# Masks of the local attention made by one 16-bit two-source instruction, with the four tiles innermost

## The chip, the cores and the metric

The kernel runs on the 8 NeuronCores of one Trainium2 chip. Each core computes two of the 16 sequences and doesn't talk to the others. The time is the device time of the slowest core, in microseconds. Each core has the engines PE (matmul), DVE (vector), ACT (scalar activations), POOL and the DMA queue SP; every engine works through its own list of instructions in order and waits on semaphores.

## The reference, cut to what matters

The input x is 16 x 512 x 128. After a layernorm it goes through a causal attention of 16 heads and, beside it, through two layers of a local transformer (8 heads of 64, windows of 64 tokens). The change lies in the local attention of a layer:

```
bq = q.reshape(b, h, w, WINDOW, d) * QK_SCALE
bk, bv = look_around(bk), look_around(bv)      # own window and the one before
sim = einsum('bhwid,bhwjd->bhwij', bq, bk)
mask = (i < j) | (i > j + WINDOW) | (j == -1)
sim = where(mask, -finfo.max, sim)
attn = softmax(sim, axis=-1)
out = einsum('bhwij,bhwjd->bhwid', attn, bv)
```

## The kernel before

The work of a core is a list of tasks, `ORDER`, read from the string `COURSE`, which was written down with the help of a small model of step lengths (`STEPS`, `played`). Every engine's program walks through the same list and emits its part of each task, so the order on each engine is fixed; tasks of the causal attention (`a_...`) and of the local layers (`f_...`) are interleaved. Eight PSUM banks are used as a ring: PE raises `filled` of a bank, the reader raises `read`.

A local layer of a sequence is done for four pairs of heads (128 columns, `j` is the head of a pair). There are 2 layers x 2 sequences x 4 pairs = 16 pairs in a run, in four stages. For one pair:

- `f_max`: PE writes the band mask (L1239) and the products of queries and keys (L1243) of both heads into two banks. DVE reduces each bank to the row maximum of each of the four tiles of 128 queries, `maxf` (L1026), then makes eight 128 x 128 bf16 tiles `below` = `keys_of` minus maximum, one `TENSOR_SCALAR` instruction for each head and tile, with the maximum as a per-partition fp32 scalar (L1034). `keys_of` holds the mask of the first tile and that of the others. DVE raises `below_ready` after each head. The first head's four instructions wait for the first reduction only, the second head's for the second.
- `f_st`: PE waits for the second `below_ready` (L1280) and for its banks, multiplies each `below` tile, as the stationary operand, by the identity (L1287), which writes mask minus maximum transposed into the bank, and adds the products of keys and queries (L1290). ACT takes Exp of both banks into `lprobs` (L862).
- `f_pv`, for each head: PE waits until both Exp of the pair have read their banks and multiplies `lprobs` by the values (L1317). DVE takes the reciprocal of the sums (L1045) and writes the normalised rows into `Of` (L1051).
- `f_ot`: PE transposes `Of` (L1178), once DVE has written both heads. PE's transposes of `x_res`, `Oa`, `qn`, `kn` and of `yT` at the very end of a sequence (task `out`, after the DVE sum of L1149) go through the same line.

`maxf` and `below` have two buffers each, for even and odd pairs. `leading` (L1184) is a view of the upper 16 bits of fp32 words, so a bf16 operand with a step of two elements; L1225 and L1243 read it. `keys_of` is loaded with the other constant tables by two DMAs from `in_tables`; the second one holds `band` and `keys_of`. In the profile, for a matmul `bank<-a,b`, b is the stationary operand, whose load is a row of PEld of its own.

Of the kernel before, what the change touches and what calls it, by code (L numbers as in the profile page):

```python
# [30 lines left out]
BF16 = mybir.dt.bfloat16  # L31
ALU = mybir.AluOpType
# [6 lines left out]
P = 128  # L39
TILES = SEQ // P  # L40
# [10 lines left out]
BLOCK = WINDOW  # L51
# [6 lines left out]
MASK_BAND = -float(2.0 ** 110)  # L58
# [358 lines left out]
def constant_tables():  # L417

    row, col = np.arange(P)[:, None], np.arange(P)[None, :]
# [7 lines left out]
    is_prior = row // BLOCK != col // BLOCK  # L427
    keys_of = np.where(np.where(is_prior, col % BLOCK < row % BLOCK, col % BLOCK > row % BLOCK), MASK_BAND, 0.0)
    keys_of = np.stack([np.where(is_prior & (row < BLOCK), MASK_BAND, keys_of), keys_of], axis=1)
    minus = np.zeros((P, P))  # L430
    minus[list(MAX_ROWS)] = -1.0
    diagonal, ahead = np.zeros((P, 2, P)), np.zeros((P, HEAD))
    for k in range(P):
        if k % HEAD:
            diagonal[k, 0, k % HEAD] = diagonal[k, 1, HEAD + k % HEAD] = MASK_ROW
        else:
# [3 lines left out]
                 keys_of=keys_of)  # L440
# [24 lines left out]
def prenorm_attention_and_local_transformer(nc, x, W_qkv, W_out, wqkv, wo, w1, w2, vectors, head_scales, rope,  # L465
                                            tables_of, out):
    ctx = ExitStack()
    with ctx:
        def sb(name, shape, dt=F32):
            return ctx.enter_context(nc.sbuf_tensor(name, shape, dt))  # L470

        def sem(name):
            return ctx.enter_context(nc.semaphore(name))
# [3 lines left out]
        def split_weights(name, columns):  # L477
# [22 lines left out]
        identb, minus_rows, diagonal, ahead, future, band, keys_of = (  # L500
            const_tables[:, TABLES[name][0]:TABLES[name][1]]
            for name in ("identb", "minus_rows", "diagonal", "ahead", "future", "band", "keys_of"))
        keys_of = keys_of.rearrange("p (s n) -> p s n", s=2)
        minus_half = sb("minus_half", [P, LHEADS])
# [42 lines left out]
        V_shifted = sb("V_shifted", [P, TILES, LHEADS, HEAD + 1])  # L547
        maxf = [sb(f"maxf{b}", [P, 2, TILES]) for b in range(2)]
        below = [sb(f"below{b}", [P, 2, TILES, P], BF16) for b in range(2)]

# [49 lines left out]
        squares_ready = Signal(sem("squares_ready"), dict(f_q="q", f_k="k"))  # L600
        below_ready = Signal(sem("below_ready"), dict(f_max=range(2)))
        rec_ready = Signal(sem("rec_ready"), dict(a_pv="r", f_pv="r"))
# [335 lines left out]
        def _(dve):  # L938
            v = nc.vector
# [29 lines left out]
            for i, task in ORDER:  # L969
# [18 lines left out]
                elif kind == "a_proj":  # L988
                    p = task[1]
# [10 lines left out]
                elif kind == "a_max":  # L1000
                    p = task[1]
# [4 lines left out]
                    j0, t0 = earlier(i, task, lambda t: t[0] == "a_neg" and t[1] % 2 == p % 2)  # L1006
                    psum.wait_filled(dve, j0, t0, "m")
                    for u, parts in enumerate(MAX_USES):
                        for j in range(2):
                            psum.wait_filled(dve, i, task, (u, j))  # L1010
                            for t, at in parts:
                                n = (t + 1) * P
# [4 lines left out]
                elif kind == "f_max":  # L1017
# [4 lines left out]
                    j0, t0 = earlier(i, task, lambda t: t[0] == "f_max" and t[2] % 2 == p % 2)  # L1022
                    below_ready.wait(dve, j0, t0, 1)
                    for j in range(2):
# [6 lines left out]
                    for j in range(2):  # L1031
                        psum.wait_read(dve, i, task, (0, j))
                        for t in range(TILES):
                            ins = v.tensor_scalar(below[p % 2][:, j, t, :], keys_of[:, min(t, 1), :], maxf[p % 2][:, j, t:t + 1], None,  # L1034
                                                  ALU.subtract)
                        ins.then_inc(below_ready.sem, 1)
                elif kind in ("a_pv", "f_pv"):
# [119 lines left out]
        def _(pe):  # L1157
# [23 lines left out]
            def tile(t):  # L1181
                return slice(t * P, (t + 1) * P)
# [5 lines left out]
            for i, task in ORDER:  # L1188
# [89 lines left out]
                elif kind == "f_st":  # L1278
                    _, l, p = task
                    below_ready.wait(pe, i, ("f_max", l, p), 1)  # L1280
                    after = []
# [3 lines left out]
                    for j in range(2):  # L1285
                        for t in range(TILES):
                            mm(bank[j][:, tile(t)], below[p % 2][:, j, t, :], identb[:, :], start=(t == 0), stop=False)  # L1287
                    for b in range(BLOCKS):
# [172 lines left out]
```

## Time and profile before

| | us |
|---|---|
| median of 3 runs (lowest to highest) | 353.26 (353.11 to 353.61) |
| the profiled execution, its own time | 353.9 |
| its span on the slowest core, core 5 | 352.1 |
| spans of the eight cores | 350.0 to 352.1 |

| engine of core 5 | busy us | share of the span |
|---|---|---|
| PE | 331.9 | 94% |
| PEld (weight loads, beside PE) | 255.0 | 72% |
| DVE | 297.5 | 84% |
| ACT | 200.2 | 57% |
| POOL | 131.0 | 37% |

The span runs from the first to the last instruction of a core; the execution's own time has some 2 us around it. The granted TensorE clock of core 5 was 0.988 of full speed over the span. The busy time of PE counts an instruction from its start to its modelled end, and matmuls overlap, so that short pauses can hide in it. The eight cores do the same work on other data, and one of them, the slowest, is shown.

### The profile page before, as it was taken

How to read it: one execution, taken by the hardware profiler on the slowest of the kernel's cores; microseconds unless marked ns; L12 is line 12 of the kernel's file. 1: busy time of each engine (PE TensorE's matmuls, PEld its weight loads, DVE VectorE, ACT ScalarE, POOL GpSimd, SP SyncE). 2: the span in 40 equal slices, each digit the busy share in tenths (PEclk: the TensorE clock that was granted, in tenths of full speed). 3: DMA queues.
4: the chain of work that ended last, by engine and by line, in shares of the span. 5: the costliest groups of instructions: out<-in, count | busy, mean ns of one | idle time of the engine just before them, and what ended most of it. 6: DMA issues, size and time to landing. Idle time of an engine off the chain costs nothing.

```text
span 352.1 us, 11425 instructions; the slowest of 8 cores (350.0 to 352.1 us)
## 1 busy us (share of the span) xinstructions
PE 331.9 (94%) x4586; PEld 255.0 (72%) x4586; DVE 297.5 (84%) x821; ACT 200.2 (57%) x363; POOL 131.0 (37%) x137
## 2 busy tenths in 40 slices
PE   8779997889999999899999999999999999999993
PEld 3557866777688757776788877776888776876871
DVE  4889998998898998969987799899788998878454
ACT  3938577364557837346587844334776764543650
POOL 5166777000386880000877640001887620000100
PEclk9969999999999999999999999999999999999998
DMA  7993000000000060001000003000000022010000
GB/s 196 286 298 82 29 4 2 3 4 2 2 2 1 3 156 13 3 6 57 4 0 3 3 17 93 5 2 2 2 0 6 3 43 65 17 50 2 2 2 30
DMA packets 5443, 13.15 MB, mean 37 GB/s; under 512 B 784, under 2 KB 1424, under 8 KB 5136
## 3 DMA queue, kind: packets, MB, share of 16 engines
q1 hardware_dynamic: 5392, 12.43, 13.1%
q8 instruction: 37, 0.61, 0.7%
q14 instruction: 14, 0.11, 0.1%
HBM read 8.18 MB, written 0.52 MB: 25 GB/s over the span
## 4 chain that ended last, share of the span: by engine, by line
PE 63%; DVE 24%; issue 5%; POOL 3%; DMA 2%; SPq 1%; ACT 1%; DVEq 0%; POOLq 0%; ACTq 0%
PE bank L1171 7%; PE bank L1302 7%; PE bank L1270 7%; PE bank L1178 7%; PE bank L1173 6%; PE bank L1172 6%; DVE bank L1013 3%; DVE below L1034 3%; PE bank L1364 3%; PE bank L1317 3%; PE bank L1290 3%; PE bank L1265 2%; DMA Lqkv_raw<-in_wqkv 2%; PE bank L1402 2%; DVE maxf L1026 2%
## 5 line engine op out<-in xcount | busy, mean ns | idle before, releaser
L778 POOL TENSOR_SCALAR ssc<-ss 128x8 f32<-128x8 f32 x32 | 12.7, 398 | 142.4 <-DVE ss L1079 141.8
L1013 DVE CUSTOM_DVE_ANT_0 bank<-bank,const_tables 128x128 f32<-128x128 f32 (+3 forms) x128 | 58.4, 531 | 1.4 <-PE bank L1225 1.4
L780 POOL TENSOR_TENSOR rnorm<-ssc,minus_half 128x8 f32<-128x8 f32 x32 | 53.9, 1684 | 2.7
L855 ACT ACTIVATE probs<-bank 128x512 f32<-128x512 f32 (+1 forms) x96 | 43.1, 537 | 7.1 <-PE bank L1274 6.8
L1270 PE MATMUL bank<-of_pair 64*128 64x384 f32 (+3 forms) x384 | 43.9, 347 | 0.0
L1302 PEld LDWEIGHTS bank<-Va,probs 128*64 128x64 f32 x1280 | 39.2, 138 | 4.7 <-issue 4.2
L1302 PE MATMUL bank<-Va,probs 128*64 128x65 f32 x1280 | 42.2, 224 | 0.0
L862 ACT ACTIVATE lprobs<-bank 128x512 f32<-128x512 f32 x32 | 17.4, 595 | 37.7 <-PE bank L1290 37.5
L1270 PEld LDWEIGHTS bank<-of_pair 64*128 64x128 f32 x384 | 30.8, 187 | 1.1
L892 ACT ACTIVATE scratch<-bank 128x512 f32<-128x512 f32 x32 | 19.4, 607 | 16.9 <-PE bank L1173 11.4
L1171 PE MATMUL bank<-Lqkv_hi,shifted_hi 128*128 128x512 f32 x48 | 23.4, 488 | 4.4 <-DVE Lqkv_lo L975 4.3
L1072 DVE TENSOR_TENSOR scratch<-bank,rope_t 128x512 f32<-128x512 f32 x32 | 22.0, 688 | 4.7 <-ACT scratch L892 2.2
L993 DVE SCALAR_TENSOR_TENSOR of_pair<-bank,vecs,of_pair 128x512 fp32r<-128x512 f32 x32 | 22.5, 746 | 2.1 <-ACT of_pair L833 2.0
L833 ACT ACTIVATE of_pair<-bank,vecs 128x512 fp32r<-128x512 f32 x32 | 20.9, 698 | 4.7 <-PE bank L1173 4.3
L1026 DVE TENSOR_REDUCE maxf<-bank 128x4 f32<-128x512 f32 x32 | 20.5, 683 | 2.4 <-PE bank L1243 2.3
L1034 DVE TENSOR_SCALAR below<-const_tables,maxf 128x128 bf16<-128x128 bf16 x128 | 22.2, 250 | 0.1
L1075 DVE TENSOR_TENSOR scratch<-bank,rope_t 128x512 f32<-128x512 f32 x32 | 21.8, 683 | 0.0
L1079 DVE TENSOR_REDUCE ss<-scratch 128x8 f32<-128x512 f32 x32 | 21.7, 677 | 0.0
L785 POOL TENSOR_TENSOR scratch<-scratch 128x512 f32<-128x512 f32 x16 | 20.9, 1304 | 0.0
L770 POOL TENSOR_TENSOR lrstd<-lvar,minus_half 128x4 f32<-128x4 f32 x4 | 4.1, 1017 | 43.2 <-DVE lvar L1095 43.2
L1173 PE MATMUL bank<-Lqkv_lo,shifted_hi 128*128 128x512 f32 x48 | 19.2, 400 | 0.0
L1172 PE MATMUL bank<-Lqkv_hi,shifted_lo 128*128 128x512 f32 x48 | 19.1, 398 | 0.0
(147 smaller groups left out, 850.2 us busy)
## 6 DMA issues: line engine op xcount, KB each, us to landing
V_shifted<-Vf SPq DMA_DIRECT2D x4, 520.0 KB, 4.7
V_shifted<-Vf SPq DMA_DIRECT2D x4, 390.0 KB, 6.5
Wqkv_raw<-in_W_qkv SPq DMA_DIRECT2D x6, 256.0 KB, 8.0
Lqkv_raw<-in_wqkv SPq DMA_DIRECT2D x6, 256.0 KB, 9.7
x_res<-in_x SPq DMA_DIRECT2D x4, 256.0 KB, 3.1
rope_t<-in_rope SPq DMA_DIRECT2D x2, 512.0 KB, 6.9
Lw_raw<-in_w SPq DMA_DIRECT2D x2, 341.0 KB, 10.5
Wout_raw<-in_W_out SPq DMA_DIRECT2D x2, 256.0 KB, 8.5
```

The lines of the kernel that those rows point to most:

```text
L780: g.tensor_tensor(rnorm[s][:, :], ssc[:, :], minus_half[:, :], ALU.pow).then_inc(rnorm_ready.sem, 1)
L855: psum.raise_read(a.activation(probs[j][:, at:at + n], psum.bank(i, task, (u, j))[:, 0:n], ACT.Exp, scale=float(HEAD) ** -0.5), i, task, ( ...
L993: psum.raise_read(v.scalar_tensor_tensor(flat[1][:, :], psum.bank(i, task, m)[:, :], bqkv[:, c:c + 1], flat[0][:, :].bitcast(F32), ALU.add ...
L1013: ins = v.tensor_tensor_reduce(psum.bank(i, task, (u, j))[:, at:at + n], psum.bank(i, task, (u, j))[:, at:at + n], future[:, SEQ - n:SEQ], ...
L1026: psum.raise_read(v.tensor_reduce(maxf[p % 2][:, j, :], tiles_of(psum.bank(i, task, (0, j))[:, :]), AX.X, ALU.max), i, task, (0, j))
L1034: ins = v.tensor_scalar(below[p % 2][:, j, t, :], keys_of[:, min(t, 1), :], maxf[p % 2][:, j, t:t + 1], None, ALU.subtract)
L1171: mm(dst, left[0], right[0], start=True, stop=False)
L1172: mm(dst, left[1], right[0], start=False, stop=False)
L1173: return mm(dst, left[0], right[1], start=False, stop=True)
L1178: ins = nc.tensor.transpose(bank[:, t * P:(t + 1) * P], src(t), ident[:, :])
L1270: mm(bank[j][:, at:at + SEQ - k * P], K[of_k][HALF[j], tile(k)], Q[of_q][HALF[j], k * P:SEQ], start=False, stop=False)
L1302: ins = mm(bank[part, t * (HEAD + 1):(t + 1) * (HEAD + 1)], probs[j][:, at + part.start:at + part.stop], Va[p // 2 % 2][:, k, 2 * (p % 2) ...
```

## The change

The table `keys_of` grows from two masks to four, one for each tile, with the tile as the innermost index. The maxima are written as bf16 instead of fp32. `below` gets the order head, key, tile instead of head, tile, key. The eight `TENSOR_SCALAR` instructions of a pair become one `TENSOR_TENSOR` over 2 x 128 x 4 elements for each partition, which subtracts the maxima (repeated along the keys) from the table (repeated along the heads). It waits for both reductions, and `below_ready` is raised once for a pair. PE reads the weights of a tile as `below[p % 2][:, j, :, t]`, every fourth element, a step of 8 bytes.

```diff
@@ constant_tables
-    keys_of = np.stack([np.where(is_prior & (row < BLOCK), MASK_BAND, keys_of), keys_of], axis=1)
+    keys_of = np.stack([np.where(is_prior & (row < BLOCK), MASK_BAND, keys_of)] + [keys_of] * (TILES - 1), axis=2)
@@ tiles
-        keys_of = keys_of.rearrange("p (s n) -> p s n", s=2)
+        keys_of = keys_of.rearrange("p (n t) -> p n t", t=TILES)
...
-        maxf = [sb(f"maxf{b}", [P, 2, TILES]) for b in range(2)]
-        below = [sb(f"below{b}", [P, 2, TILES, P], BF16) for b in range(2)]
+        maxf = [sb(f"maxf{b}", [P, 2, TILES], BF16) for b in range(2)]
+        below = [sb(f"below{b}", [P, 2, P, TILES], BF16) for b in range(2)]
...
-        below_ready = Signal(sem("below_ready"), dict(f_max=range(2)))
+        below_ready = Signal(sem("below_ready"), dict(f_max="b"))
@@ DVE, f_max
-                    below_ready.wait(dve, j0, t0, 1)
+                    below_ready.wait(dve, j0, t0, "b")
...
                     for j in range(2):
                         psum.wait_read(dve, i, task, (0, j))
-                        for t in range(TILES):
-                            ins = v.tensor_scalar(below[p % 2][:, j, t, :], keys_of[:, min(t, 1), :], maxf[p % 2][:, j, t:t + 1], None,
-                                                  ALU.subtract)
-                        ins.then_inc(below_ready.sem, 1)
+                    v.tensor_tensor(below[p % 2][:, :, :, :], keys_of.unsqueeze(1).broadcast_to([P, 2, P, TILES]),
+                                    maxf[p % 2][:, :, :].unsqueeze(2).broadcast_to([P, 2, P, TILES]), ALU.subtract).then_inc(below_ready.sem, 1)
@@ PE, f_st
-                    below_ready.wait(pe, i, ("f_max", l, p), 1)
+                    below_ready.wait(pe, i, ("f_max", l, p), "b")
...
-                            mm(bank[j][:, tile(t)], below[p % 2][:, j, t, :], identb[:, :], start=(t == 0), stop=False)
+                            mm(bank[j][:, tile(t)], below[p % 2][:, j, :, t], identb[:, :], start=(t == 0), stop=False)
```

## Rows read from the trace of the kernel before

**Rows 1.** Busy us by engine, summed over windows 61:78, 133:150, 208:230, 288:305.

```profile
sum 73.00, PE 68.50 PEld 55.16 DVE 66.48 ACT 33.93 POOL 0.00; mean PE 17.13 PEld 13.79 DVE 16.62 ACT 8.48 POOL 0.00
```

**Rows 2.** Who waited for L1034's masks: us in total, times.

```profile
  PEld bank L1287: 0.2, 1
```

**Rows 3.** Timeline of DVE, 69 to 73: start us, us, instruction, [idle before].

```profile
69.40 1.28 DVE L1026 TENSOR_REDUCE maxf<-bank 128x4 f32<-128x512 f32 x2
70.60 1.39 DVE L1034 TENSOR_SCALAR below<-const_tables,maxf 128x128 bf16<-128x128 bf16 x8
71.89 0.18 DVE L1045 RECIPROCAL rec_f<-bank 128x4 f32<-128x4 f32 x1
72.11 0.42 DVE L1051 TENSOR_TENSOR Of<-bank,rec_f 128x256 f32<-128x256 f32 x1
```

**Rows 4.** DVE groups by line and shape: count, busy us, mean ns, idle before.

```profile
L1034 DVE TENSOR_SCALAR below<-const_tables,maxf 128x128 bf16<-128x128 bf16 x128 | 22.2, 250 | 0.1
...
L1051 DVE TENSOR_TENSOR Of<-bank,rec_f 128x256 f32<-128x256 f32 x32 | 13.6, 425 | 2.2
...
L1085 DVE TENSOR_TENSOR scratch<-scratch 128x512 f32<-128x512 f32 x16 | 10.9, 684 | 0.0
```

**Rows 5.** Weight loads and matmuls: groups by line and shape, then two timeline rows.

```profile
L1287 PE MATMUL bank<-const_tables,below 128*128 128x128 bf16 x128 | 9.9, 220 | 0.5 <-DVE Of L1051 0.5
...
L1287 PEld LDWEIGHTS bank<-const_tables,below 128*128 128x128 bf16 x128 | 7.4, 97 | 3.2 <-issue 2.1 <-DVE below L1034 0.2
...
L1178 PEld LDWEIGHTS bank<-ident,Of 128*128 128x128 f32 x64 | 7.1, 140 | 5.2 <-DVE Of L1051 3.9 <-issue 0.5
...
L1225 PEld LDWEIGHTS bank<-of_pair 64*128 64x128 bf16 x128 | 4.6, 96 | 3.6 <-ACT probs L855 1.4 <-issue 1.2
...
70.78 0.62 PE L1287 MATMUL bank<-const_tables,below 128*128 128x128 bf16 x8
...
95.23 0.18 PEld L1274 LDWEIGHTS bank<-const_tables 64*128 64x128 bf16 x8
```

**Rows 6.** Timeline of PE: the five stalls A, B, C, D, E, in order.

```profile
73.26 0.65 PE L1178 MATMUL bank<-ident,Of 128*128 128x128 f32 x4 [0.42 <-DVE Of L1051]
...
77.06 0.65 PE L1178 MATMUL bank<-ident,Of 128*128 128x128 f32 x4 [0.48 <-DVE Of L1051]
...
145.91 0.66 PE L1178 MATMUL bank<-ident,Of 128*128 128x128 f32 x4 [1.00 <-DVE Of L1051]
...
222.96 0.44 PE L1178 MATMUL bank<-ident,Of 128*128 128x128 f32 x2 [0.56 <-DVE Of L1051]
...
305.47 0.66 PE L1178 MATMUL bank<-ident,yT 128*128 128x128 f32 x4 [0.60 <-DVE yT L1149]
```

**Rows 7.** Timeline beside each stall: ACT's two Exp, then the first matmul of `f_pv`.

```profile
72.55 1.08 ACT L862 ACTIVATE lprobs<-bank 128x512 f32<-128x512 f32 x2 [3.06 <-PE bank L1290]
73.85 0.27 PE L1317 MATMUL bank<-V_shifted,lprobs 128*64 128x65 f32 x1
...
76.70 1.08 ACT L862 ACTIVATE lprobs<-bank 128x512 f32<-128x512 f32 x2 [0.83 <-PE bank L1290]
77.88 0.24 PE L1317 MATMUL bank<-V_shifted,lprobs 128*64 128x65 f32 x1 [0.17 <-issue]
...
144.61 1.08 ACT L862 ACTIVATE lprobs<-bank 128x512 f32<-128x512 f32 x2 [3.15 <-PE bank L1290]
146.49 0.27 PE L1317 MATMUL bank<-V_shifted,lprobs 128*64 128x65 f32 x1
...
222.10 1.08 ACT L862 ACTIVATE lprobs<-bank 128x512 f32<-128x512 f32 x2 [3.16 <-PE bank L1290]
223.54 0.27 PE L1317 MATMUL bank<-V_shifted,lprobs 128*64 128x65 f32 x1
...
305.00 1.09 ACT L862 ACTIVATE lprobs<-bank 128x512 f32<-128x512 f32 x2 [2.08 <-PE bank L1290]
306.93 0.27 PE L1317 MATMUL bank<-V_shifted,lprobs 128*64 128x65 f32 x1
```

**Rows 8.** DMA issues: the constants of the local layers, KB, us to landing.

```profile
const_tables<-in_tables SPq DMA_DIRECT2D x1, 224.0 KB, 10.6
```

## The prediction, made before the changed kernel was run

> **What bounds the kernel now.** I read the busy times by stage first, because the change touches only the masked local attention, which comes in four stages. Over them PE is busy 68.50 of 73.00 us, DVE 66.48, POOL not at all [rows 1]. So two engines are nearly full, and a saving on DVE counts only where PE stands still for it. The records of who waited for the masks say next that PE waited for `below` itself once, for 0.2 us [rows 2]: making the masks earlier buys nothing by itself. The timeline of DVE shows what it may buy instead: DVE works its queue in order, and behind the eight mask instructions of a pair stand the reciprocal and the product that make `Of` [rows 3]. The timeline of PE has five places in the four stages where PE was idle and DVE had worked on a mask just before: four transposes of `Of` (call them A, B, C, D) and one of `yT` (E), 0.42, 0.48, 1.00, 0.56 and 0.60 us, 3.06 us in all [rows 6]. That is all that this change can reach directly. Last I read ACT beside these places: `f_pv` needs the two Exp of `lprobs`, which run at the same moments as the stalls and may be late next [rows 7].
>
> **The slot of a pair on DVE.** Before: the first mask instruction starts at 70.60, while the second reduction still runs (69.40 + 1.28 = 70.68), since it needs only the first one's result; the next instruction of DVE starts at 71.89. The eight take 1.29 us of queue, with a duration of 1.39 [rows 3]. After: one instruction that reads both results, so it must wait for the second reduction. A dependent DVE instruction starts 0.04 after its producer's end (reciprocal 71.89 + 0.18 = 72.07, `Of` at 72.11) [rows 3], so it starts at about 70.71, 0.11 later than before: this part of the change is a cost, 16 x 0.11 = 1.8 us of DVE. The new instruction has 1024 elements per partition, 16-bit, two sources. No row shows such a form, so I bound it. One element a cycle: fp32 with 256 and 512 elements takes 425 and 684 ns [rows 4], a slope of 1.01 ns, so 1024 take 684 + 512 x 1.01 = 1.20 us. Two elements a cycle: as long as 512 at one a cycle, 0.68 us. Below that I don't go: at four a cycle it would take as long as 256 elements do at one, 0.42, and nothing here hints at it. Above, if each of the 256 runs of four elements lost one element's time, 1.20 + 0.27 = 1.47 us. I take 0.68, by the nearest row: the 16-bit mask instruction with 128 elements takes 250 ns [rows 4] against 0.18 us for the 4-element reciprocal [rows 3], (250 - 180) / 124 = 0.56 ns per element, so 16-bit data already streams faster than 1.01 here; and the innermost run of all three operands is contiguous in the new layout, which is what the layout does.
>
> The Trainium skill, VectorE: DVE Perf Modes, section What auto-detection actually checks, has a two-source operation run at two elements a cycle if every tensor is 16-bit with step 1, which also speaks for 0.68; no run here shows it yet.
>
> The next DVE instruction starts 0.10 before the end of the group (71.89 against 70.60 + 1.39) [rows 3]; kept, the slot ends at 70.71 + 0.68 - 0.10 = 71.29 instead of 71.89: 0.60 us less per pair, 16 x 0.60 = 9.6 us of DVE work. At 1.20 us it would be 0.08 less per pair, at 1.47 us 0.19 more. The reductions write 16-bit instead of fp32 maxima; they read a PSUM bank of 512 elements for 4 results, so I count no change.
>
> **What reaches the end.** At each stall the gain is the smaller of what DVE is early by and what the next late thing allows, which is `f_pv` waiting for the second Exp. Its smallest lag in these rows is at B: Exp ends at 76.70 + 1.08 = 77.78, `f_pv` starts at 77.88, 0.10 later [rows 7]. So B gains nothing, though DVE's stall goes. A: Exp ends 73.63, `f_pv` 73.85, so 0.22 - 0.10 = 0.12. C: 145.69 and 146.49, 0.80 - 0.10 = 0.70; DVE runs there without a pause through the masks of two pairs, so it is early by 0.60 to 1.2 and I take the 0.70. D: 223.18 and 223.54, 0.26. E: 306.09 and 306.93, room for 0.74, DVE gives 0.60. Sum 0.12 + 0 + 0.70 + 0.26 + 0.60 = 1.68 us. The stalls lie behind six of the sixteen pairs (C behind two). The other ten have their masks ready long before PE comes and no stall behind them: nothing. Once gained, the time stays, since PE is the fuller engine in each stage and its later waits follow its own earlier work.
>
> **The weights of TensorE.** `below` is the stationary operand; 128 loads now take every fourth element. Before, a load lasts 97 ns; the eight matmuls of a pair take 0.62 us with 220 ns for one, so loads and matmuls follow each other every (620 - 220) / 7 = 57 ns [rows 5]. A step of two is shown: L1225 loads the upper halves of fp32 words, 128 columns, in 96 ns, no more than the contiguous ones. And a load isn't at its limit at 57 ns: where the matmuls are short, eight loads of 128 columns on half the rows come in 0.18 us, (180 - 96) / 7 = 12 ns apart, so 24 ns for all rows [rows 5]. Doubled, it is still under 57. I cost it at nothing; the cover is the 128-column matmul of each load. The bound on the other side: a load like the fp32 ones, 140 ns, with all of the extra 43 ns exposed, is 128 x 43 = 5.5 us on PE. A gain is excluded, since the matmuls set the pace.
>
> **The rest.** The mask constants grow by 256 columns, 64 KB, in a transfer of 224 KB that lands in 10.6 us [rows 8] among the first loads; its first reader is the first mask stage after 60 us, and the transfers queued behind it on SP (w1, wo, w2, the second layer's weights) are read later still: nothing. One semaphore count less per pair: PE always waited for the second, so nothing.
>
> Against the profiled execution: 353.9 - 1.7 = 352.2 us. The median of the runs is 353.26, 0.6 below that execution; 353.26 - 1.7 = 351.6.
>
> **Rivals.** (1) No change. The instruction runs at one element a cycle and saves 0.08 us per pair, or the gains at C and E meet another late transfer of work. For it: no two-source 16-bit row exists, and innermost runs of only four elements with a repeated middle dimension are unusual. Against it: the rate of the 16-bit masks. It gives 0 to -0.4 us, 353.1. (2) Slower: the strided loads. The place is each `f_st` block of PE, eight loads a pair, on the way from the masks to the Exp that PE then waits for. The price is 0 to 43 ns a load; against a gain of 1.7 us it decides from 1.7 / 128 = 13 ns exposed per load, and at 43 it gives 353.26 - 1.7 + 5.5 = 357.1. For it: PE is the fuller engine and no row has a step of four. Against it: step two is free, and there is a factor of two in hand. (3) More than forecast: the wait for the Exp gives way too, or ACT also starts earlier, and the five idle times go whole, 3.06 us: 350.2. For it: all five end with a product that stands behind a mask in DVE's queue. Against it: at B the Exp ends at the same time whatever DVE does.
>
> The Trainium skill, SBUF — State Buffer, section Door 1: The DMA port swizzle, speaks against the change: SBUF is read in lines of 16 bytes, and at least two reads of a line are needed to hide its latency. With a step of four 16-bit elements a line serves two, just the least that this rule allows, where it served eight before; it makes rival 2 live but doesn't give it a price.
>
> **How the numbers follow.** Forecast with its neighbours up to rival 3 (350.2 to 352.5): 0.62. Rival 1: 0.22. Rival 2: 0.13, with all prices above 13 ns. A gain beyond 3.1 us: 0.03. What a measurement can tell from no change is about 0.2%, 0.7 us. Faster by more: 0.62 + 0.03 = 0.65; within: 0.22; slower: 0.13. The range reaches from rival 3 through rival 1 and the mild end of rival 2: 350.2 to 354.0, leaving out some 0.03 below and 0.11 above.
>
> **What would show each step.** One DVE instruction for `below`, 16 times, near 684 ns (1200: rival 1). It starts 0.04 after the second reduction ends. DVE's busy time falls by 16 x (1.39 - 0.68) = 11.4 us. The stationary loads of L1287's successor stay at 97 ns and eight of their matmuls at 0.62 us (rival 2: more in either). The stalls at C and E shrink, and A, C and D end with `f_pv` 0.10 after the Exp. If the stalls vanish and the time doesn't move, the limit was elsewhere and the step "what reaches the end" is wrong.

## The result and the profile after

| | before | after |
|---|---|---|
| median of 7 runs each, us | 353.42 | 351.94 |
| the profiled execution, us | 353.9 | 351.95 |
| its span on the slowest core, us | 352.1 (core 5) | 350.2 (core 6) |
| DVE, busy us and instructions | 297.5, 821 | 287.5, 709 |

The ratio after to before is 0.9957, with a 95% interval of 0.9945 to 0.9968: 1.5 us faster (1.1 to 1.9), where 351.6 and 1.7 us were forecast. The sum came out near; several of its terms did not.

The page of the changed kernel, span, busy times and its lines of groups that matter here (in this kernel all lines behind L1033 stand two lower than before: L1285 for L1287, L1176 for L1178, L1315 for L1317, L1049 for L1051):

```profile
span 350.2 us, 11315 instructions; the slowest of 8 cores (348.2 to 350.2 us)
PE 331.9 (95%) x4586; PEld 255.4 (73%) x4586; DVE 287.5 (82%) x709; ACT 199.8 (57%) x363; POOL 131.0 (37%) x137
```

The four windows of [rows 1] again, and the groups by line and shape of [rows 2, 4, 5], on core 6:

```profile
sum 73.00, PE 69.39 PEld 57.02 DVE 56.83 ACT 34.85 POOL 0.00; mean PE 17.35 PEld 14.25 DVE 14.21 ACT 8.71 POOL 0.00
...
L1033 DVE TENSOR_TENSOR below<-const_tables,maxf 128x1024 bf16<-128x1024 bf16 x16 | 11.1, 693 | 2.1
L1285 PE MATMUL bank<-const_tables,below 128*128 128x128 bf16 x128 | 10.1, 222 | 0.5 <-DVE Of L1049 0.5
L1285 PEld LDWEIGHTS bank<-const_tables,below 128*128 128x128 bf16 x128 | 7.9, 115 | 3.1 <-issue 2.3
L1176 PE MATMUL bank<-ident,Of 128*128 128x128 f32 x64 | 10.2, 281 | 0.2 <-DVE Of L1049 0.2
L1315 PE MATMUL bank<-V_shifted,lprobs 128*64 128x65 f32 x256 | 17.9, 223 | 2.3 <-ACT lprobs L862 1.6 <-issue 0.6
```

In the four stages DVE went from 66.5 us busy (core 5) to 56.8 (core 6), PE from 68.5 to 69.4: DVE is no longer nearly full. The last two lines tell the story of the change. Before, on core 6 too, PE stood 2.5 us ahead of the transposes of `Of` and 1.2 us ahead of the first `f_pv` matmuls (0.9 of it for the Exp); now 0.2 and 2.3 (1.6 for the Exp). The wait for DVE has in large part become a wait for ACT. The loads of the masks last 115 ns instead of 98. The two rows of the kernel before, on core 6:

```profile
L1178 PE MATMUL bank<-ident,Of 128*128 128x128 f32 x64 | 10.1, 281 | 2.5 <-DVE Of L1051 2.5
L1317 PE MATMUL bank<-V_shifted,lprobs 128*64 128x65 f32 x256 | 18.0, 224 | 1.2 <-ACT lprobs L862 0.9 <-issue 0.2
```

DVE in the stretch of [rows 3], on core 6:

```profile
68.11 1.29 DVE L1026 TENSOR_REDUCE maxf<-bank 128x4 bf16<-128x512 f32 x2 [0.43 <-PE bank L1241]
69.53 0.69 DVE L1033 TENSOR_TENSOR below<-const_tables,maxf 128x1024 bf16<-128x1024 bf16 x1
70.14 0.17 DVE L1043 RECIPROCAL rec_f<-bank 128x4 f32<-128x4 f32 x1
70.35 0.42 DVE L1049 TENSOR_TENSOR Of<-bank,rec_f 128x256 f32<-128x256 f32 x1
```

The reductions end at 68.11 + 1.29 = 69.40 and the mask instruction starts 0.13 later. Its slot is 70.14 - 69.53 = 0.61 us. From the first reduction to the reciprocal it takes 2.03 us, against 71.89 - 69.40 = 2.49 [rows 3]; the medians over the 16 pairs are 2.03 and 2.50. So a pair saves 0.47 us of DVE, where 0.60 was forecast.

The places A, C, D and E, on core 6 (B looks as A): the transposes that stood, the two Exp, the first matmul of `f_pv`:

```profile
72.03 0.66 PE L1176 MATMUL bank<-ident,Of 128*128 128x128 f32 x4
71.80 1.08 ACT L862 ACTIVATE lprobs<-bank 128x512 f32<-128x512 f32 x2 [3.07 <-PE bank L1288]
72.98 0.24 PE L1315 MATMUL bank<-V_shifted,lprobs 128*64 128x65 f32 x1 [0.30 <-issue]
...
144.15 0.66 PE L1176 MATMUL bank<-ident,Of 128*128 128x128 f32 x4 [0.22 <-DVE Of L1049]
143.63 1.09 ACT L862 ACTIVATE lprobs<-bank 128x512 f32<-128x512 f32 x2 [3.17 <-PE bank L1288]
144.82 0.24 PE L1315 MATMUL bank<-V_shifted,lprobs 128*64 128x65 f32 x1
...
220.47 1.08 ACT L862 ACTIVATE lprobs<-bank 128x512 f32<-128x512 f32 x2 [3.17 <-PE bank L1288]
221.66 0.24 PE L1315 MATMUL bank<-V_shifted,lprobs 128*64 128x65 f32 x1 [0.29 <-issue]
...
303.27 0.65 PE L1176 MATMUL bank<-ident,yT 128*128 128x128 f32 x4 [0.55 <-DVE yT L1147]
302.84 1.08 ACT L862 ACTIVATE lprobs<-bank 128x512 f32<-128x512 f32 x2 [2.10 <-PE bank L1288]
304.73 0.27 PE L1315 MATMUL bank<-V_shifted,lprobs 128*64 128x65 f32 x1
```

At A, C and D the stall ahead of the transposes is gone or down from 1.00 to 0.22, and `f_pv` starts 0.10 after the second Exp (72.98 against 72.88, 144.82 against 144.72, 221.66 against 221.55; by the rows' rounding 0.11 at D). At E nearly nothing changed: 0.55 us of stall for 0.60, and `f_pv` 0.81 after the Exp.

**A ledger of TensorE.** All the kernels here issue the same matmuls in the same order, so one can subtract the start of each matmul from its start in the kernel before and see where time is won. The startup up to 60 us differs by one to three us from core to core and run to run, whatever the kernel; from there on the cores agree mostly within 0.1 us a stretch. In the profiled runs of e2, e6, e9 and e10 some cores were granted less TensorE clock, 0.91 instead of 0.99, and took some 14 us longer, so these kernels are read from cores 2 and 3, which had 0.99, and their whole times are left aside. The table gives what TensorE gained (-) or lost (+) against the kernel before in each stretch, in us, mean of cores 2 and 3. A and B lie in the first stretch, C in the third, D in the fourth, E in the last.

| kernel | 60-90 | 90-121 | 121-178 | 178-250 | 250-290 | 290-330 | 60-330 |
|---|---|---|---|---|---|---|---|
| after | -0.03 | -0.19 | -0.59 | -0.20 | -0.25 | -0.08 | -1.35 |
| e1_keys_inner | +0.13 | -0.20 | +0.21 | -0.07 | -0.26 | +0.42 | +0.23 |
| e2_fp32_maxima | +0.15 | -0.18 | +0.16 | -0.05 | -0.26 | +0.45 | +0.27 |
| e3_contiguous_loads | -0.11 | -0.19 | -0.68 | -0.25 | -0.26 | -0.11 | -1.60 |
| e4_step_eight | +0.27 | -0.17 | -0.26 | +0.05 | -0.26 | +0.10 | -0.27 |
| e5_by_head | -0.04 | -0.19 | -0.60 | -0.21 | -0.26 | -0.54 | -1.84 |
| e6_made_twice | +0.37 | -0.17 | +0.29 | +0.03 | -0.26 | +0.17 | +0.43 |
| e7_two_Of | -0.04 | -0.20 | -0.61 | -0.23 | -0.25 | -0.43 | -1.76 |
| e8_shifted | -0.03 | -0.19 | -0.50 | -0.20 | -0.24 | -0.43 | -1.59 |
| e9_half_exp_before | -0.28 | -0.20 | +0.04 | -0.08 | -0.26 | -0.20 | -0.98 |
| e10_half_exp_after | -1.26 | -0.18 | -0.73 | -0.64 | -0.26 | -0.40 | -3.47 |
| e11_before_shifted | 0.00 | -0.18 | +0.10 | -0.04 | -0.26 | +0.11 | -0.28 |
| e12_shifted_twice | -0.04 | -0.01 | -0.62 | -0.21 | -0.26 | -0.43 | -1.56 |

In the row of the changed kernel two things stand out that the prediction didn't have: 0.19 and 0.25 us gained in stretches without one of the five places, and only 0.08 at E.

### The profile page after: what moved, and what is told of

Its sections match the earlier page's. It is cut to its first block, busy times and chain, and to the rows that moved or that the text cites. A ratio compares the mean times of both kernels' runs of the same rounds, so it can differ in the third digit from the quotient of the medians.

```text
span 350.2 us, 11315 instructions; the slowest of 8 cores (348.2 to 350.2 us)
## 1 busy us (share of the span) xinstructions
PE 331.9 (95%) x4586; PEld 255.4 (73%) x4586; DVE 287.5 (82%) x709; ACT 199.8 (57%) x363; POOL 131.0 (37%) x137
## 4 chain that ended last, share of the span: by engine, by line
PE 73%; DVE 16%; issue 4%; POOL 4%; ACT 3%; DVEq 0%; POOLq 0%; ACTq 0%
PE bank L1300 9%; PE bank L1169 8%; PE bank L1176 8%; PE bank L1268 7%; PE bank L1170 7%; PE bank L1171 7%; PE bank L1315 4%; PE bank L1288 4%; PE bank L1362 3%; DVE bank L1013 3%; PE bank L1263 2%; PE bank L1400 2%; PE bank L1223 2%; PE bank L1285 2%; PE bank L1161 2%
## 5 line engine op out<-in xcount | busy, mean ns | idle before, releaser
L1026 DVE TENSOR_REDUCE maxf<-bank 128x4 bf16<-128x512 f32 x32 | 20.6, 684 | 5.4 <-PE bank L1241 5.4
L1315 PE MATMUL bank<-V_shifted,lprobs 128*64 128x65 f32 x256 | 17.9, 223 | 2.3 <-ACT lprobs L862 1.6
L1315 PEld LDWEIGHTS bank<-V_shifted,lprobs 128*64 128x64 f32 x256 | 16.1, 138 | 4.7 <-issue 2.6
```

Of the source, the lines that this page charges most:

```text
L1315: ins = mm(bank[HALF[b % 2], t * (HEAD + 1):(t + 1) * (HEAD + 1)], lprobs[j][:, b * BLOCK:(b + 1) * BLOCK], V[:, t, 2 * p + j, :], start=T ...
```

## The experiments

**Is it the faster instruction, and who makes it fast?** Two kernels keep the single instruction and take its rate away, each in another way. In the first the keys are innermost, so the maximum is repeated along the innermost index, and TensorE reads contiguous weights:

```diff
-        below = [sb(f"below{b}", [P, 2, P, TILES], BF16) for b in range(2)]
+        below = [sb(f"below{b}", [P, 2, TILES, P], BF16) for b in range(2)]
...
-                                    maxf[p % 2][:, :, :].unsqueeze(2).broadcast_to([P, 2, P, TILES]), ALU.subtract).then_inc(below_ready.sem, 1)
+                                    maxf[p % 2][:, :, :].unsqueeze(3).broadcast_to([P, 2, TILES, P]), ALU.subtract).then_inc(below_ready.sem, 1)
...
-                            mm(bank[j][:, tile(t)], below[p % 2][:, j, :, t], identb[:, :], start=(t == 0), stop=False)
+                            mm(bank[j][:, tile(t)], below[p % 2][:, j, t, :], identb[:, :], start=(t == 0), stop=False)
```

> One two-source 16-bit instruction a pair as in the changed kernel, but with the old order head, tile, key, so the maximum is repeated along the innermost index and TensorE loads contiguous columns again. Theory (the layout is what buys the second element a cycle): the instruction takes 1.20 us instead of 0.69, from the start of the first reduction to DVE's next instruction it is 2.54 us against 2.03 (changed) and 2.50 (before), the stalls A, C, D, E come back, and the time is that of before within 0.4 us (353.0 to 353.6). The loads fall from 113 to 98 ns. Rival (16 bits alone buy it): 0.69 us, and 351.7 to 351.9.

The group lines of core 3:

```profile
L1033 DVE TENSOR_TENSOR below<-const_tables,maxf 128x1024 bf16<-128x1024 bf16 x16 | 19.6, 1226 | 2.1
L1285 PEld LDWEIGHTS bank<-const_tables,below 128*128 128x128 bf16 x128 | 7.4, 98 | 3.2 <-issue 2.4
```

1226 ns, and 2.56 us from the first reduction to the instruction behind the masks. Measured 353.61 us, ratio to before 1.0006 (0.9997 to 1.0015): the whole gain is gone. The second keeps the new layout and makes the maxima fp32 again:

```diff
-        maxf = [sb(f"maxf{b}", [P, 2, TILES], BF16) for b in range(2)]
+        maxf = [sb(f"maxf{b}", [P, 2, TILES]) for b in range(2)]
```

> The changed kernel with the maxima in fp32, as they were; the masks and constants stay 16-bit, and the layout is the new one. Theory (the instruction runs at two elements a cycle only when every operand is 16-bit and steps by one): 1.23 us for the mask instruction, 2.56 us from the first reduction to the instruction behind the masks, the stalls A, C, D and E back: 353.6 us. Rival (only the two large operands count): 0.69 us and 351.9.

The same 1226 ns, and in the ledger the same row within 0.05 us. So the small operand, eight values for each partition, is enough to lose the rate: it has to be 16-bit and must not be repeated along the innermost index. The two large operands were left as they are.

**Is it DVE's queue and nothing else?** The mask instruction is issued twice, the first time into a tile that nobody reads:

```diff
-                    v.tensor_tensor(below[p % 2][:, :, :, :], keys_of.unsqueeze(1).broadcast_to([P, 2, P, TILES]),
+                    for copy in range(2):
+                        ins = v.tensor_tensor((made_before if copy == 0 else below[p % 2])[:, :, :, :], keys_of.unsqueeze(1).broadcast_to([P, 2, P, TILES]),
```

> The changed kernel, with the mask instruction of each pair issued twice, the first time into a tile that nobody reads: what DVE saved comes back while TensorE's loads stay as in the changed kernel. Theory (the change gains through the earlier start of the product Of in DVE's queue and through nothing else): from the first reduction to the instruction behind the masks 2.03 + 0.61 = 2.64 us, 0.14 more than the 2.50 before, so A, C and D come back whole and the time is 353.3 + 0.3 (loads) + some 0.3 (A to E a little longer than before) = 353.9 us. Rival (the gain comes from something else in the change): it stays near 351.9.

The waits ahead of the transposes of `Of` come back, on core 3:

```profile
L1179 PE MATMUL bank<-ident,Of 128*128 128x128 f32 x64 | 10.1, 281 | 3.1 <-DVE Of L1052 3.1
```

In the ledger A to D lose 0.37, 0.29 and 0.03 us against before, where the changed kernel gained 0.03, 0.59 and 0.20. The two gains of 0.17 and 0.26 us in the other stretches stay, as they do in e1 and e2: they don't hang on how long the masks take. Where they come from is told below.

**What do the strided loads cost?** First none: the weights of a tile are read as contiguous columns of `below`, and since that mixes keys and tiles, all masks are set to zero, so the attention is unmasked and the output differs.

```diff
-                            mm(bank[j][:, tile(t)], below[p % 2][:, j, :, t], identb[:, :], start=(t == 0), stop=False)
+                            mm(bank[j][:, tile(t)], below[p % 2][:, j, t * (P // TILES):(t + 1) * (P // TILES), :].rearrange("p n t -> p (n t)"), identb[:, :], start=(t == 0), stop=False)
```

> The changed kernel, with TensorE loading 128 neighbouring elements of the mask tile instead of every fourth. It gets wrong masks that way, so the table of masks is all zero and the local attention isn't masked; DVE does the same work. Theory (the longer load is exposed once in each block of eight, not on every load): loads 98 ns, the eight matmuls of a block 0.40 us from first to last start instead of 0.42, 16 x 0.017 = 0.27 us less on PE, of which at most that reaches the end: 351.6 to 351.9. Rival (all 128 loads are exposed by 16 ns): 2.0 us less, 349.9.

Then a step of eight elements:

```diff
-        below = [sb(f"below{b}", [P, 2, P, TILES], BF16) for b in range(2)]
+        below = [sb(f"below{b}", [P, 2, P, 2 * TILES], BF16) for b in range(2)]
...
-                    v.tensor_tensor(below[p % 2][:, :, :, :], keys_of.unsqueeze(1).broadcast_to([P, 2, P, TILES]),
+                    v.tensor_tensor(below[p % 2][:, :, :, 0:TILES], keys_of.unsqueeze(1).broadcast_to([P, 2, P, TILES]),
```

> The tiles of masks lie eight elements apart instead of four (every other four are a gap that nobody writes or reads), so a load of TensorE takes one 16-bit element out of every 16 bytes where the changed kernel takes two. What the kernel computes stays the same. Theory (the extra time of a load comes from how many stretches of SBUF it touches, and beyond the 57 ns spacing of the matmuls it is exposed): a load of the masks rises from 113 ns, the first to the last start of a pair's eight matmuls rises from 0.42 us to about 0.8 us (spacing about 110 ns), so PE loses some 0.4 us x 16 = 6 us and the time is about 357 us. Rival (the extra 16 ns of a load is a fixed price of leaving step one or two): load 113 ns, eight matmuls 0.42 us, 351.9 us. The mask instruction of DVE stays at 0.69 us by both, since its runs of four elements stay contiguous; if it went to 1.2 us the time would be 353.3 with unchanged loads.

The loads of e3 and of e4, on core 3 each:

```profile
L1285 PEld LDWEIGHTS bank<-const_tables,below 128*128 128x128 bf16 x128 | 7.4, 97 | 3.2 <-issue 2.3
```

```profile
L1285 PEld LDWEIGHTS bank<-const_tables,below 128*128 128x128 bf16 x128 | 9.4, 149 | 3.1 <-issue 2.3
```

| step of the weights | one load, ns | first to eighth matmul start, ns | TensorE 60-330 us against e3 | median, us |
|---|---|---|---|---|
| 1 (e3) | 97 | 401 | 0 | 351.65 |
| 4 (after) | 115 | 418 | +0.25 | 351.94 |
| 8 (e4) | 149 | 483 | +1.33 | 352.90 |

The step of four costs 418 - 401 = 17 ns once a block: 16 x 17 = 0.27 us, which is the 0.25 of the ledger. The 17 ns lie between the first and the second matmul of a block, 83 ns instead of 66; from there on they still follow every 56 ns. At a step of eight the first distance is 113 ns and the others 61 to 63, and the 82 ns more a block come to 16 x 82 = 1.3 us. Both theories for e4 failed: the price isn't fixed, since 115 ns became 149, and the spacing didn't rise to some 110 ns.

The Trainium skill, SBUF — State Buffer, section Door 1: The DMA port swizzle, holds that two reads of a 16-byte line are what full bandwidth needs, and puts the step that is still free at eight bf16 elements. By either a step of four would be free; the trace shows 115 ns instead of 97 with exactly two reads a line, and the measurement decides. That a step of eight, one read a line, costs more still (149 ns) fits the first and not the second.

**Is it the Exp that caps A to D?** The Exp of the local attention is taken on half of the columns, before and after, the other half being 1.0 from the start:

```diff
-                        psum.raise_read(a.activation(lprobs[u][:, :], psum.bank(i, task, (0, u))[:, :], ACT.Exp), i, task, (0, u))
+                        psum.raise_read(a.activation(lprobs[u][:, 0:SEQ // 2], psum.bank(i, task, (0, u))[:, 0:SEQ // 2], ACT.Exp), i, task, (0, u))
...
+            for part in lprobs:
+                v.memset(part[:, :], 1.0).then_inc(spare_ready, 1)
```

> The kernel before, with the Exp of the local attention computed on the first 256 of its 512 columns alone; the other half of lprobs holds 1.0 from the start, so the output differs. Two Exp then take about 0.54 us less (two copies with 682 columns take 1.45 us against 1.08 for two Exp with 512, 1.09 ns a column). Theory (the matmuls of f_pv wait at the places where they start 0.10 after the second Exp; here those are five of sixteen, with 0.24, 0.05, 0.04, 0.05 and 0.04 us of idle TensorE ahead of them that an earlier Exp can give back): 0.4 us faster, 352.8 us; the stalls A to E ahead of the transposes stay, since DVE makes them. Rival (the Exp isn't a limit): 353.2 us.

> The same edit in the changed kernel: the Exp on half the columns, the rest of lprobs at 1.0 from the start, output differs. Theory (in the changed kernel the Exp is what caps A, B, C and D): eight matmuls of f_pv start 0.10 after the second Exp, with 0.37, 0.77 (no more than 0.54 can come of it), 0.05, 0.08, 0.04, 0.36, 0.05 and 0.04 us of idle TensorE ahead of them; they come 0.54 us earlier at most, 1.5 us in sum, so 350.4 us, and the gain of the change between this pair of kernels is about 2.4 us instead of 1.4. Rival (something else caps them, DVE or the transfers): the gain stays 1.4 us, so 351.4 us where the kernel before with half the Exp has 352.8.

Two Exp now take 0.66 us instead of 1.08. At A of e10, on core 3, and the wait of `f_pv` for ACT over the run:

```profile
69.72 0.66 ACT L863 ACTIVATE lprobs<-bank 128x256 f32<-128x256 f32 x2 [3.07 <-PE bank L1292]
69.95 0.66 PE L1180 MATMUL bank<-ident,Of 128*128 128x128 f32 x4
70.53 0.27 PE L1319 MATMUL bank<-V_shifted,lprobs 128*64 128x65 f32 x1
...
L1319 PE MATMUL bank<-V_shifted,lprobs 128*64 128x65 f32 x256 | 18.2, 224 | 0.5 <-ACT lprobs L863 0.5
```

`f_pv` follows the transposes without a pause. By the ledger the change is worth 3.47 - 0.98 = 2.49 us between this pair, all of it in the stretches of the five places (0.98, 0.77, 0.56, and 0.20 with E); in the real pair those stretches give 0.03 + 0.59 + 0.20 + 0.08 = 0.90. So the Exp does cap what DVE's time is worth: A and B gain nothing in the real kernel and nearly 1 us here. Two things in these rows aren't the Exp's doing. e9 fills `lprobs` with two DVE instructions that the kernel before doesn't have, and shows the gains of 0.20 and 0.26 us outside the five places without any part of the change; they are taken up next, with the pauses of DVE. Without them e9 gained 0.52 us, where 0.4 was expected. And e10 gained 2.12 us on the changed kernel, where 1.5 was expected; 0.32 of it lies at E, where its two more DVE records move the pause too. Of the whole times one of e10 can be read, 350.41 us, where 350.4 was expected; e9 has none.

**Why did E not gain, and what gained at 105 and 270 us?** At E of the changed kernel DVE stands between the reciprocal and `Of`, on core 6:

```profile
300.27 0.69 DVE L1033 TENSOR_TENSOR below<-const_tables,maxf 128x1024 bf16<-128x1024 bf16 x1
300.88 0.17 DVE L1043 RECIPROCAL rec_f<-bank 128x4 f32<-128x4 f32 x1
301.51 0.42 DVE L1049 TENSOR_TENSOR Of<-bank,rec_f 128x256 f32<-128x256 f32 x1 [0.46 <-DVE rec_f L1043]
```

It is 0.46 us idle, although the reciprocal's result is there. Everywhere else in this trace `Of` starts 0.03 to 0.11 behind the reciprocal's end. The first guess was the wait for the transposes that still read `Of`: two buffers for it.

```diff
-        Of = sb("Of", [P, TILES, P])
+        Of = [sb(f"Of{b}", [P, TILES, P]) for b in range(2)]
...
-                    rec, dst, ot = (rec_a, Oa, "a_ot") if kind == "a_pv" else (rec_f, Of, "f_ot")
+                    rec, dst, ot = (rec_a, Oa, "a_ot") if kind == "a_pv" else (rec_f, Of[task[2] % 2], "f_ot")
```

> The changed kernel with two buffers for Of, for even and odd pairs, so that DVE's first write to Of doesn't wait for PE's transposes of the pair before. Theory (at E the next late thing was that wait): E, where the changed kernel gained 0.10 us, gains 0.5 to 0.6 in all, A to D stay as they are, 0.3 to 0.5 us less: 351.4 to 351.6. Rival (E is held by DVE's own queue, 0.6 us of masks saved are used up before it): no change, 351.9.

E gains 0.35 us more than in the changed kernel, and nothing else moves (351.77 us, ratio 0.9962, 0.9946 to 0.9978). But the edit also removes a record from DVE's program ahead of E, and that is enough: the next kernel leaves `Of` alone and adds 26 waits at DVE's start, on a semaphore that has long been raised.

```diff
             v.memset(spare[:, :], 0.0).then_inc(spare_ready, 1)
+            for _ in range(26):
+                dve.wait_ge(spare_ready, 1)
```

> The changed kernel with 26 waits that are already fulfilled at the head of DVE's program, some 1.3 us while DVE has nothing to do. They bring the instruction of L1102 at 105 us back to the place in DVE's list that it had before (the 315th record of DVE, now 289th). Theory (the changed kernel's extra 0.2 us between 102 and 121 us comes from a pause of 0.3 us that DVE makes at that place of its list, not from the masks): the pause before L1102 at 105 us is back and 0.2 us of gain there is gone; the other place, at 283 us, keeps its gain. Rival (DVE came earlier because of its masks): nothing moves.

E gains the same 0.35 us (351.99 us in one run), so the buffer had nothing to do with it. The pause expected at 105 us didn't come. Counting DVE's records in the trace, semaphore waits included, tells why: two waits merge into one record, so the shift was 13 and not 26. And it gives a rule for the pauses. DVE pauses some 0.35 us between record 59, 187, 315, 443 and so on, every 128, and the record behind it; where it waits or works anyway, nothing is seen of it. In the kernel before, record 315 is the wait of the product `ff` at 105 us and record 827 that of the same product at 270 us; in the changed kernel, with some seven records fewer for each pair, record 827 is the wait of `Of` at E. The kernel before, core 6:

```profile
104.34 0.67 DVE L1079 TENSOR_REDUCE ss<-scratch 128x8 f32<-128x512 f32 x1
105.24 0.75 DVE L1104 SCALAR_TENSOR_TENSOR ff<-ff,vecs,bank 128x512 f32<-128x512 f32 x1 [0.23 <-issue]
```

Idle for "issue", that is for nothing that the profile shows. The rule was then put to the test from both sides: the kernel before, with the 26 waits, should lose both pauses; the changed one, with 52, should get the first one back, since the wait of its `ff` at 105 us is record 289 + 26 = 315. The edits are that of e8 on the kernel before, and `range(52)` on the changed one.

> The kernel before, with 26 waits that are fulfilled already at the head of DVE's program (they leave 13 records). No part of the change is in it. Theory (DVE pauses about 0.35 us once every 128 of its records, at records 59, 187, 315 and so on, whatever stands there; in the kernel before records 315 and 827 are the product ff that TensorE's transposes wait for): ff at 105.2 us and at 269.6 us starts some 0.3 us earlier, and TensorE's work behind it, the transposes of kn and of a_neg, comes 0.18 and 0.27 us earlier against the kernel before; the stalls A to E stay; 353.3 - 0.45 = 352.9 us. Rival (the two gains outside the masks that the changed kernel shows come from its shorter masks): nothing moves, 353.3 us.

> The changed kernel with 52 fulfilled waits at the head of DVE's program, 26 records. The product ff at 105.7 us then becomes record 289 + 26 = 315. Theory of the pause every 128 records: ff is held there about 0.3 us again and TensorE's work behind it comes 0.18 us later than in the changed kernel; at E record 827 is then a reduction at 290 us, the product Of isn't held, and E comes 0.35 us earlier: 351.9 + 0.18 - 0.35 = 351.8 us. Rival (the pause depends on something else, such as which instructions run before it): no place moves, or ff isn't held: 351.9 or 351.6.

Core 6 of e11, then of e12:

```profile
105.90 0.68 DVE L1081 TENSOR_REDUCE ss<-scratch 128x8 f32<-128x512 f32 x1
106.49 0.74 DVE L1106 SCALAR_TENSOR_TENSOR ff<-ff,vecs,bank 128x512 f32<-128x512 f32 x1
```

```profile
104.47 0.68 DVE L1079 TENSOR_REDUCE ss<-scratch 128x8 f32<-128x512 f32 x1
105.39 0.75 DVE L1104 SCALAR_TENSOR_TENSOR ff<-ff,vecs,bank 128x512 f32<-128x512 f32 x1 [0.24 <-issue]
...
300.65 0.17 DVE L1045 RECIPROCAL rec_f<-bank 128x4 f32<-128x4 f32 x1
300.93 0.42 DVE L1051 TENSOR_TENSOR Of<-bank,rec_f 128x256 f32<-128x256 f32 x1
...
342.70 0.74 DVE L1126 SCALAR_TENSOR_TENSOR yT<-bank,vecs,resid 64x512 f32<-64x512 f32 x1 [1.52 <-PE bank L1402]
```

`ff` starts 0.59 us after the reduction in e11 (no pause) and 0.92 in e12 (the pause is back). In the ledger e11 gains 0.18 and 0.26 us where the changed kernel does, without any part of the change, and e12 loses the first of them and gains 0.35 at E, each at the place named beforehand. As whole times they tell little: e11 took 353.32 us (ratio 1.0004, 0.9992 to 1.0015) and not 352.9, e12 352.23 (0.9970, 0.9954 to 0.9986) and not 351.8. For e12 the rule itself explains most of it: record 955 = 59 + 7 x 128 is now the wait of the `yT` of the last line above, on the way to the end, and TensorE's last transposes come 0.37 us later. In e11 record 955 is the wait of the `yT` of E, which costs the 0.11 in the last stretch. So the ledger has 0.28 us of gain left for e11, which is the very edge of its interval; the 0.4 us expected lie outside it, and why its whole time shows nothing stays open.

**Is there a better version?** Two instructions for each pair, one for each head, so that the first needn't wait for the second reduction:

```diff
-                    v.tensor_tensor(below[p % 2][:, :, :, :], keys_of.unsqueeze(1).broadcast_to([P, 2, P, TILES]),
-                                    maxf[p % 2][:, :, :].unsqueeze(2).broadcast_to([P, 2, P, TILES]), ALU.subtract).then_inc(below_ready.sem, 1)
+                        ins = v.tensor_tensor(below[p % 2][:, j, :, :], keys_of, maxf[p % 2][:, j:j + 1, :].broadcast_to([P, P, TILES]), ALU.subtract)
+                    ins.then_inc(below_ready.sem, 1)
```

> The one mask instruction of a pair is made as two, one for each head (128x512 each), so the first waits for the first reduction alone. Theory (the start 0.13 us after the second reduction is the price of needing it, and a slot of 512 elements is half of 1024 plus a fixed part of some 0.08 us): from the first reduction to the instruction behind the masks it takes 1.20 + 2 x 0.34 = 1.88 us instead of 2.03, each instruction 0.42 to 0.43 us. Reached of this at the end: nothing at A, B, C and D, where the Exp ends 0.10 before the matmul that needs it; at E up to 0.35 + 0.15 us, where 0.35 is there only because one more record a pair moves DVE's pause off the product Of. So 351.4 to 351.6 us. Rival (two instructions cost as much more as the earlier start gives): 2.03 us or more per pair, and 351.6 from the pause alone. If neither moves, 351.9.

Core 3:

```profile
67.27 1.29 DVE L1026 TENSOR_REDUCE maxf<-bank 128x4 bf16<-128x512 f32 x2 [0.69 <-PE bank L1241]
68.48 0.75 DVE L1033 TENSOR_TENSOR below<-const_tables,maxf 128x512 bf16<-128x512 bf16 x2
69.15 0.17 DVE L1043 RECIPROCAL rec_f<-bank 128x4 f32<-128x4 f32 x1
```

From the first reduction to the reciprocal 1.88 us (median 1.90), as expected, and in the ledger 0.5 us better than the changed kernel, nearly all of it at E. But e7, e8 and e12 gain 0.35 us at E by the moved pause alone (-0.43 in the ledger, against -0.54 here), so the two instructions themselves are worth 0.11 us. The whole time doesn't show the 0.5 us: 352.27 us, ratio 0.9964 (0.9951 to 0.9978). In the profiled run core 4, the slowest, was 1.7 us behind core 6 by 33 us already and stayed so. The gain of 0.5 us is shown for TensorE's work between 60 and 330 us, not for the time of the kernel.

## Why the forecast was right, and where it was wrong

**What bounds it.** That the change acts through DVE's queue on `Of`, and not through the masks being earlier, held: with the saved time put back (e1, e2, e6) the stalls are back. Nobody waits for the mask instruction in the changed kernel.

**The slot.** 693 ns against 684 for the instruction: the choice of two elements a cycle was right, and 417 ns for 512 elements gives (693 - 417) / 512 = 0.54 ns an element. The group in e5, core 3:

```profile
L1033 DVE TENSOR_TENSOR below<-const_tables,maxf 128x512 bf16<-128x512 bf16 x32 | 12.0, 417 | 0.1
```

The Trainium skill, VectorE: DVE Perf Modes, section What auto-detection actually checks, lets a two-source operation run at two elements a cycle when every tensor is 16-bit with step one; the trace agrees, 693 ns with that kept and 1226 ns in both ways of breaking it. The step "starts 0.04 after its producer's end" failed: it was 0.13. Between the reduction and the mask instruction DVE's records have a semaphore wait of its own, which the reciprocal and the product of [rows 3] don't have; where they have one, as at E of e12, they too are 0.11 apart (300.82 and 300.93); that would account for 0.07 of the 0.09. So 0.47 us were saved for each pair and not 0.60. That cost nothing at A to D, where the Exp is the cap. DVE's busy time fell by 297.5 - 287.5 = 10.0 us and not by 11.4: the old masks ran 0.08 us a pair, 1.3 us in all, under the second reduction, which the forecast's difference of durations leaves out.

**What reaches the end.** With the price of the loads left out (e3), the stretches of A and B, of C and of D gave 0.11, 0.68 and 0.25 us, where 0.12 + 0, 0.70 and 0.26 were forecast, and e10 shows that the cap was the one named. The term of E failed: 0.60 forecast, 0.08 to 0.11 measured. 0.13 of that is the later start; 0.35 is DVE's pause that the change moved onto `Of` there.

**The weights of TensorE.** "I cost it at nothing; the cover is the 128-column matmul of each load" failed: a load takes 18 ns more, which the matmuls cover for all loads of a block but the first, 17 ns a block and 0.25 us in sum. Rival 2 had the right place and a price far below its point of decision: 17 ns for eight loads is 2 ns each, against 13.

**What was missing.** 0.19 + 0.25 us at 105 and 270 us, from pauses of DVE that the shorter program moved away; the prediction had said that all the change can reach directly are the five stalls.

The sum, with the ledger's numbers: 1.68 forecast, less 0.04 (A, C and D together), less 0.49 (E), less 0.25 (loads), plus 0.44 (moved pauses) = 1.34, and 1.35 were measured between 60 and 330 us. The forecast of 1.7 us for the whole came out at 1.5 partly by luck: the pauses that moved away gave 0.44 us, which makes up for most of the 0.49 us lost at E, 0.35 of them to a pause of the same kind.

## What to carry to other kernels

When an engine's time is bought back, read at each stall what comes next and cap the gain by that: here 16 x 0.47 = 7.5 us of DVE's queue were worth 0.9 us at the end, and half an Exp made the same change worth 2.5. A small operand that breaks the fast form (fp32, or repeated along the innermost index) halves the rate of the whole instruction. Differences of a few tenths of a us can come from where an instruction falls in the program; subtract the start times of the same instructions in both traces, and shift the program by a few idle records before a cause is named.

## What was not expected of the hardware

- DVE pauses about 0.35 us once every 128 of its records, whatever stands there, where it would otherwise have started at once; adding or removing idle records ahead moved the pause away from its place in e7, e8, e9 and e11 and back to it in e12. Moving it is worth or costs 0.2 to 0.4 us at each place that TensorE waits for. It goes with a transfer on an instruction queue. The page of the changed kernel has that queue as

```profile
q14 instruction: 13, 0.11, 0.1%
```

  and its packets in the traces are of 8192 bytes. From 60 us on each trace, on each core, has one of them for each 128 DVE records, from 3.9 us before to 1.4 us behind record 187, 315 and so on, and moving with them; only four others (five in e5 and e8) have no such record. Where the pause can be seen, the packet starts 0.65 to 0.68 us behind the start of the late record:

| trace | late record, its start, us | packet starts, us |
|---|---|---|
| before, core 6 | 316, `ff`, 105.24 | 105.89 |
| before, core 6 | 828, `ff`, 269.58 | 270.24 |
| after, core 6 | 828, `Of`, 301.51 | 302.19 |
| e11, core 6 | 956, `yT`, 304.30 | 304.98 |
| e12, core 6 | 316, `ff`, 105.39 | 106.06 |

  So each pause goes with one such packet. That the packets carry DVE's instructions is argued from their moving with DVE's records and not shown. The pause ends before its packet starts, so DVE doesn't wait for that packet; what it does in the 0.35 us stays open. The Trainium skill, Vector Engine (DVE) Microarchitecture Reference, section Instruction fetch and dispatch (NX sequencer), gives an instruction of DVE 64 bytes; by that an estimate for 128 of them is 8192 bytes, and the trace agrees.
- A load of 128 x 128 16-bit weights takes 97 ns contiguous, 115 with a step of four, 149 with eight, and of these 0, 17 and 82 ns are exposed once for each block of eight. With a step of two, 64 x 128 weights take 96 ns [rows 5].
- A DVE instruction that needs the result of the reduction right ahead of it starts 0.13 us after its end; one that doesn't starts 0.08 before.
